# Token-major differences formed from tokens that DMAs move down one partition, in seven of eight chunks

## The diff under test

In all chunks but the last, `dif` no longer comes from flipping `eT` back. The normalised tokens go to four buffers `xnt1`, which lie in the first eight of the 24 blocks of `h` (the gate products), free between the down product of one chunk and the gate products of the next. ScalarE's queue issues DMAs that write each tile one partition lower into `dif` (112 rows, then 15 rows; the last row goes to partition 0 of the next tile's buffer, and across chunks by way of a row in HBM). VectorE then subtracts in place, `dif = xnt1 - dif`. The feature-major `eT` stays as it was; the squares on ScalarE come one block later, and the last chunk keeps its flips.

```
 def kvr(c):                                   # TensorE
     if 1 <= eb < 3:
         x1_flip(c - 1, 2 * eb - 2)
         x1_flip(c - 1, 2 * eb - 1)
-    elif 3 <= eb < 5:
-        e_flip(c - 1, 2 * eb - 6)
-        e_flip(c - 1, 2 * eb - 5)

+xnt1 = [_r(h_sb[:, 2 * j:2 * j + 2, :], "p a t -> p (a t)") for j in range(NT)]

+def token_diffs(c, j):                        # VectorE
+    t = 4 * c + j
+    e.wait_ge(sh[j], 32 * (c + 1))
+    if j > 0:
+        e.wait_ge(cr[j - 1], 16 * (c + 1))
+    elif c > 0:
+        e.wait_ge(q["row"], 16 * c)
+    else:
+        e.wait_ge(q["row0_d"], 1)
+    e.tensor_tensor(dif[:, t % 5, :], xnt1[j], dif[:, t % 5, :], ALU.subtract).then_inc(q["dif_ev"], 1)

 kv(c, 1)                                      # VectorE, kvr stage
+kv(c, 2)
 diffs(L, 0)
 diffs(L, 1)
-kv(c, 2)
+kv(c, 3)
 diffs(L, 2)
 diffs(L, 3)
-kv(c, 3)
-dif_evict(L, 0)
-dif_evict(L, 1)
 kv(c, 4)
-dif_evict(L, 2)
-dif_evict(L, 3)
+token_diffs(L, 0)
+token_diffs(L, 1)
+token_diffs(L, 2)
+token_diffs(L, 3)

+def shift(c, j):                              # ScalarE
+    t = 4 * c + j
+    if t >= 5:
+        e.wait_ge(q["num_mm"], t - 3)
+    if j == 0 and c > 0:
+        e.wait_ge(cr[3], 16 * c)
+        e.dma_start(out=dif[0:1, t % 5, :], in_=row_d).then_inc(q["row"], 16)
+    e.wait_ge(q["ap1_d"], t + 1)
+    e.dma_start(out=dif[1:113, t % 5, :], in_=xnt1[j][0:112, :]).then_inc(sh[j], 16)
+    e.dma_start(out=dif[113:128, t % 5, :], in_=xnt1[j][112:127, :]).then_inc(sh[j], 16)
+    if j < 3:
+        if t >= 4:
+            e.wait_ge(q["num_mm"], t - 2)
+        e.dma_start(out=dif[0:1, (t + 1) % 5, :], in_=xnt1[j][127:128, :]).then_inc(cr[j], 16)
+    elif c + 1 < LC:
+        if c > 0:
+            e.wait_ge(q["row"], 16 * c)
+        e.dma_start(out=row_d, in_=xnt1[j][127:128, :]).then_inc(cr[j], 16)

 if c > 0:                                     # ScalarE, kvr stage, after the tanh of block eb
+    if eb < 2:
+        shift(L, 2 * eb)
+        shift(L, 2 * eb + 1)
     if 1 <= eb < 3:
         x1_evict(L, 2 * eb - 2)
         x1_evict(L, 2 * eb - 1)
-    elif 4 <= eb < 6:
-        square(L, 2 * eb - 8)
-        square(L, 2 * eb - 7)
+    elif 5 <= eb < 7:
+        square(L, 2 * eb - 10)
+        square(L, 2 * eb - 9)
```

More of the change, by code:

```diff
@@ L80, in build_fused @@
     b_d = dram("b_d", [6, 128, 4096], BF16, "Internal")
+    row_d = dram("row", [1, D], BF16, "Internal")
     es = contextlib.ExitStack()
@@ L147, in build_fused @@
              "cl0", "cl1", "cl2", "cl3", "ld0", "ld1", "ld2", "ld3", "wb0", "wb1", "wb2", "wb3", "st0", "st1",
-             "x0_tp", "x1_tp", "e_tp", "k_mm", "v_mm", "r_mm", "gate_mm", "up_mm", "o_mm", "du_mm", "dn_mm",
+             "x0_tp", "x1_tp", "e_tp", "sh0", "sh1", "sh2", "sh3", "cr0", "cr1", "cr2", "cr3", "row", "k_mm", "v_mm", "r_mm", "gate_mm", "up_mm", "o_mm", "du_mm", "dn_mm",
              "den_mm", "dots_mm", "gw_mm", "num_mm", "f1_mm", "g_tp", "tot_mm",
@@ L152, in build_fused @@
              "dpre", "bs0_d", "bn0_d", "ap0_d", "t1_d", "x1_d", "bs1_d", "bn1_d", "ap1_d", "col_d", "kv_d",
-             "e_d", "dif_ev", "den_d", "mc_d", "rs_d", "mg_d", "gw_ev", "tg_d", "h_d", "scan_d", "wkv_d", "out_d",
+             "row0_d", "e_d", "dif_ev", "den_d", "mc_d", "rs_d", "mg_d", "gw_ev", "tg_d", "h_d", "scan_d", "wkv_d", "out_d",
              "gnrm_d", "asum_d", "scl_d", "wp_d", "wl_d",
@@ L161, in build_fused @@
     st = [q["st0"], q["st1"]]
+    sh = [q["sh%d" % j] for j in range(NT)]
+    cr = [q["cr%d" % j] for j in range(NT)]
     def unit_bf(u):
@@ L480, in x1_flip @@
                 e.wait_ge(q["x0_ev"], 4 * (c + 1) + j + 3)
[L481 to L489, removed]
+            flip(j % 2, lambda b: xnt1[j][:, b * 128:(b + 1) * 128], "x1_tp")
         def last_x1_flip(j):
@@ L520, in den @@
             e.wait_ge(q["w_a"], c + 1)
-            e.wait_ge(q["dif_ev"], 4 * c + 4)
+            e.wait_ge(q["x1_ev"], 4 * c + 4)
             o = ps[:, 5, 0:NT]
@@ L542, in dots @@
             elif i == 0:
-                e.wait_ge(q["dif_ev"], 4 * c + 4)
+                e.wait_ge(q["e_d"], 4 * c + 4)
             elif i == 1:
@@ L829, in ln0_apply @@
             elif c > 1:
-                e.wait_ge(q["x1_tp"], 4 * (c - 2) + j + 3)
+                e.wait_ge(q["x0_tp"], 4 * (c - 1) + j + 3)
             e.wait_ge(q["r0_p"], 2 * c + j // 2 + 1)
@@ L867, in ln1_apply @@
         def ln1_apply(c, j):
[L868 to L871, removed]
             if c < LC:
+                o = xnt1[j]
+                e.wait_ge(q["dn_mm"], 8 * c + 5)
                 e.wait_ge(q["r1_p"], 2 * c + j // 2 + 1)
             else:
+                o = xnt[j % 2][:]
+                if j >= 2:
+                    e.wait_ge(q["x1_tp"], 4 * c + j - 1)
+                else:
+                    e.wait_ge(q["x0_tp"], 4 * c + j + 3)
                 e.wait_ge(q["r1_p"], 2 * c + j + 1)
-            e.tensor_scalar(xnt[j % 2][:], xtile(c, j), mv1[:, j, 0:1], rstd1[:, j:j + 1],
+            e.tensor_scalar(o, xtile(c, j), mv1[:, j, 0:1], rstd1[:, j:j + 1],
                             ALU.subtract, ALU.mult).then_inc(q["ap1_d"], 1)
@@ L886, in dif_evict @@
             t = 4 * c + j
-            e.wait_ge(q["e_tp"], t + 1)
+            e.wait_ge(q["e_tp"], j + 1)
             e.tensor_copy(dif[:, t % 5, :], pt[j % 2] if c < LC else pt[1]).then_inc(q["dif_ev"], 1)
+        def token_diffs(c, j):
[5 more added lines that the diff above has]
+                e.wait_ge(q["row"], 16 * c)
+            else:
+                e.wait_ge(q["row0_d"], 1)
+            e.tensor_tensor(dif[:, t % 5, :], xnt1[j], dif[:, t % 5, :], ALU.subtract).then_inc(q["dif_ev"], 1)
         def kv(c, eb):
@@ L993, in kvr @@
                     e.tensor_copy(xn1T[:, :, XO - 1:XO], xn1T[:, :, XO + T - 1:XO + T]).then_inc(q["col_d"], 1)
+                else:
+                    e.memset(dif[0:1, 0, :], 0.0).then_inc(q["row0_d"], 1)
                 for j in range(3):
@@ L1026, in ug @@
                 e.wait_ge(q["up_mm"], n + 1)
+                if hb == 0 and 0 < c < LC:
+                    e.wait_ge(cr[3], 16 * c)
                 e.tensor_tensor(h_sb[:, hb, :], ps[:, (2 * hb + 1) % 4, :], sgt[hb % 2][:], ALU.mult
@@ L1181, in x1_evict @@
             e.copy(xn1T[:, :, a:a + 128], _r(pt[j % 2] if c < LC else pt[0], "p (i t) -> p i t", i=DB)).then_inc(q["x1_ev"], 1)
+        def shift(c, j):
[3 more added lines that the diff above has]
+            if j == 0 and c > 0:
+                e.wait_ge(cr[3], 16 * c)
+                e.dma_start(out=dif[0:1, t % 5, :], in_=row_d).then_inc(q["row"], 16)
[10 more added lines that the diff above has]
+                e.dma_start(out=row_d, in_=xnt1[j][127:128, :]).then_inc(cr[j], 16)
         def square(c, j):
```

## What the kernel has to compute

```
x = L0_attn_x                                    # [8, 4096, 1024] f32
xn = layernorm(x)
s = wkv_recurrence(xn @ Wk.T, xn @ Wv.T, sigmoid(xn @ Wr.T)) @ Wo.T
g = silu((silu(xn @ wg.T) * (xn @ wu.T)) @ wd.T) # hidden 3072
x = x + s * g

xn = layernorm(x)
diffs = xn[:, 1:, :] - xn[:, :-1, :]             # token minus the token before it
# for each token: its 8 latest differences, each normalised; each one is also
# compared with 512 guidance rows (softmax) and mixed 0.6 : 0.4 with what that picks;
# the mean of the 8, weighted by position and tanh(2 * |difference|), is s
s = windows(diffs, guidance)
g = silu(xn @ (ternary(W) * scale).T)
x = x + s * g
```

## The kernel as it stood

| what | before |
|---|---|
| time, median of 3 runs | 1815.01 us (1814.96 to 1906.83) |
| profiled execution: time, span of the slowest core | 1814.65 us, 1812.2 us |
| spans of the eight cores | 1806.0 to 1812.2 us |
| granted TensorE clock, by core | 0.995 to 0.998 |
| busy: PE, PEld, DVE, ACT, POOL | 97%, 46%, 40%, 29%, 12% |
| chain that ended last | PE 93%, DMA 4%, DVE 1%, issue 1% |
| DMA share in 40 slices, first 20 (tenths) | 8999 8897 8778 7767 6685 |
| longest waits of PE | L460 for xnt L832 18.5 us, L660 for sgt L1283 7.4 us, L660 for ring 3.6 us |

### One profiled run, no edit

How to read it: one execution, slowest core, us unless ns; L and a number is a source line. 1 busy time by engine, 2 the same in 40 slices (tenths; PEclk the granted TensorE clock), 3 DMA queues, 4 the chain that set the end, 5 groups by cost and what they waited for, 6 DMA issues and landing times.

```text
span 1812.2 us, 25453 instructions; the slowest of 8 cores (1806.0 to 1812.2 us)
## 1 busy us (share of the span) xinstructions
PE 1766.4 (97%) x8898; PEld 825.0 (46%) x8898; DVE 725.6 (40%) x1253; ACT 516.6 (29%) x773; POOL 222.3 (12%) x466
## 2 busy tenths in 40 slices
PE   5998999999999999999999999999999999999996
PEld 2443444444444444444444444444444444544443
DVE  2363635433353433534335334352244423354143
ACT  2332233222423223232233223332233222332222
POOL 1101121121101111101101110101010010101020
PEclk9999999999999999999999999999999999999998
DMA  8999889787787767668565664443443443434401
GB/s 155 208 199 197 157 164 192 167 176 168 157 204 170 177 173 167 164 187 185 164 175 158 191 186 164 140 142 138 163 140 129 150 165 132 168 107 151 163 1 47
DMA packets 48218, 287.14 MB, mean 158 GB/s; under 512 B 5728, under 2 KB 6112, under 8 KB 25056
## 3 DMA queue, kind: packets, MB, share of 16 engines
q1 hardware_dynamic: 33840, 190.08, 31.2%
q0 software_dynamic: 14112, 95.43, 31.1%
q10 hardware_dynamic: 144, 0.03, 0.0%
HBM read 336.90 MB, written 44.04 MB: 210 GB/s over the span
## 4 chain that ended last, share of the span: by engine, by line
PE 93%; DMA 4%; DVE 1%; issue 1%; ACT 0%; POOL 0%; DVEq 0%; SPq 0%; POOLq 0%; ACTq 0%
PE ps L660 35%; PE ps L631 18%; PE ps L722 16%; PE ps L570 6%; PE ps L707 5%; PE ps L613 3%; PE ps L549 3%; PE ps L460 2%; DMA ring<-w_gu 2%; PE ps L758 2%; DMA tg<-wlT 1%; PE ps L608 1%; PE ps L745 1%; PE ps L604 1%; DMA xa<-x 0%
## 5 line engine op out<-in xcount | busy, mean ns | idle before, releaser
L660 PE MATMUL ps<-xn0T,ring 128*128 128x512 bf16 x3072 | 686.1, 380 | 11.1 <-ACT sgt L1283 7.4
L660 PEld LDWEIGHTS ps<-xn0T,ring 128*128 128x128 bf16 x3072 | 299.3, 98 | 368.7 <-issue 16.6
L631 PE MATMUL ps<-xn0T,ring 128*128 128x512 bf16 x1536 | 339.4, 381 | 1.4 <-ACT xn0T L1173 1.4
L1027 DVE TENSOR_TENSOR h<-ps,sgt 128x512 bf16<-128x512 f32 x192 | 132.6, 691 | 484.3 <-PE ps L660 384.3
L722 PE MATMUL ps<-ring,h 128*128 128x512 bf16 x1344 | 294.6, 379 | 0.0
L1283 ACT ACTIVATE sgt<-ps 128x512 bf16<-128x512 f32 x192 | 114.6, 597 | 459.0 <-PE ps L660 458.6
L631 PEld LDWEIGHTS ps<-xn0T,ring 128*128 128x128 bf16 x1536 | 149.5, 98 | 177.6 <-issue 4.4
L722 PEld LDWEIGHTS ps<-ring,h 128*128 128x128 bf16 x1344 | 130.7, 98 | 153.6
L570 PE MATMUL ps<-wl_tern,xn1T 128*128 128x512 bf16 x512 | 115.7, 379 | 1.8 <-ACT trs L1224 1.8
L893 DVE TENSOR_TENSOR kvs<-ps,kc 128x512 bf16<-128x512 f32 x64 | 44.2, 690 | 150.6 <-PE ps L631 150.6
L707 PE MATMUL ps<-ring,trs 128*128 128x512 bf16 x448 | 99.0, 379 | 0.0
(11 more groups left out here) (177 smaller groups left out, 1306.8 us busy)
## 6 DMA issues: line engine op xcount, KB each, us to landing
ring<-b_gu SPq DMA_DIRECT2D x54, 1024.0 KB, 5.7
ring<-w_gu POOLq DMA_DIRECT2D x42, 1024.0 KB, 13.0
ring<-b_kvr SPq DMA_DIRECT2D x36, 768.0 KB, 4.7
ring<-w_d POOLq DMA_DIRECT2D x24, 1024.0 KB, 10.8
ring<-b_d SPq DMA_DIRECT2D x22, 1024.0 KB, 5.4
ring<-w_kvr POOLq DMA_DIRECT2D x28, 768.0 KB, 9.4
out<-tg SPq DMA_DIRECT2D x30, 512.0 KB, 7.0
b_gu<-ring SPq DMA_DIRECT2D x12, 1024.0 KB, 9.9
```

What stands on the lines that cost most here:

```text
L631: m = e.matmul(ps[:, KVR_BANKS[n % 6], :], wv[:, k, i, :], xn0T[:, i, :], start=(i == 0), stop=(i == DB - 1))
L660: m = e.matmul(ps[:, (2 * hb + k) % 4, :], wv[:, hb % 2, k, i, :], xn0T[:, i, :], start=(i == 0), stop=(i == DB - 1))
L1027: e.tensor_tensor(h_sb[:, hb, :], ps[:, (2 * hb + 1) % 4, :], sgt[hb % 2][:], ALU.mult).then_inc(q["h_d"], 1)
```

## Forecast, written ahead of the run

TensorE, busy for 97% of the span, was taken to bound the kernel where the change acts. 1815 - 12.6 for the flips + 2 for stalls and later weights gave about 1804 us, 1799 to 1815 in 8 of 10 cases.

## On the chip

The edit hardly moved the run time (-0.3%).

| what | before | after |
|---|---|---|
| time, median of 9 runs each | 1814.96 us | 1809.48 us |
| ratio of undisturbed runs, 95% interval | 1 | 0.997, 0.996 to 0.998 |
| profiled execution: time, span of the slowest core | 1814.65 us, 1812.2 us | 1810.97 us, 1808.1 us |
| spans of the eight cores | 1806.0 to 1812.2 us | 1795.9 to 1808.1 us |
| granted TensorE clock, by core | 0.995 to 0.998 | 0.994 to 0.997 |

The kernel is 5.5 us faster; 10.5 to 11 us were forecast.

What follows compares the result with a forecast made beforehand.

Steps and rivals of the forecast that it cites:

- What leaves TensorE's list: In kvr, 28 flips of differences leave TensorE: fourteen pairs at 0.90 us, 12.6 us, all on the path.
- What is added: Off TensorE: about 1 MB of 2 KB packets per chunk and some eleven DMA issues on ScalarE, idle for much of kvr.
- 2 us in all were allowed: Allowance added to the time for stalls in the first three chunks and for weights that arrive later.
- Landing and traffic: Shifts landing before VectorE needs them in kvr: ample time in late chunks, tight in the first three.
- 13 us to land: From the last tile normalised, about 236 us, to VectorE wanting its shifted copy; a 768 KB write-back lands in 7.9 us.
- the way to lose: In cast chunks shift packets wait behind cast packets; VectorE and weights some 8 us late in three chunks, ending near 1826 us.

## Afterwards

### Why the prediction was right in its direction and wrong in its size

**What leaves TensorE's list: right.** The forecast was 12.6 us, 14 pairs of flips at 0.90 us. The stage where they ran went from 45.01 to 43.23 us where nothing disturbs it, 12.5 us over seven chunks, and with the shifts left out altogether the kernel took 1802.07 us against 1814.12 us.

**What is added: the step that failed.** The forecast said that the eleven or so DMA issues of a chunk (12 or 13 in the trace) fall on ScalarE, "which idles for much of each kvr block", and gave them no price. 2 us in all were allowed, for late data and late weights. What counted was not ScalarE's idle share but its order. It runs its list in order, and the issue of a shift held the list for 0.5 to 1.7 us on core 1. The change puts six issues ahead of the copies that empty the PSUM banks of the first two flipped tiles, so in chunk 1 these copies started 5 us later, and TensorE waited for the banks before it could flip tiles 2 and 3. This is the main cause of the missing gain, and it is shown: with the copies put ahead of the shifts and nothing else changed, the kernel took 1802.06 us, the same as with no shifts at all (1802.07), and TensorE's waits for these copies were gone on every core.

The issue time and the loss in each chunk, core 1 of the changed kernel (time of all shift issues in a chunk's `kvr`, and what the stage took over 43.23 us, its length without any wait):

| chunk | 1 | 2 | 3 | 4 | 5 | 6 | 7 |
|---|---|---|---|---|---|---|---|
| issues, us | 9.5 | 9.3 | 10.5 | 8.1 | 7.9 | 8.3 | 7.5 |
| excess, us | 1.50 | 1.34 | 4.34 | 0.63 | 0.28 | 0.60 | 0.00 |

That is 8.7 us on this core, 4.7 us by the medians of the cores, and 12.0 us on core 5. The time is the slowest core's, so the measured 7 us (12.5 less 5.5) lies between. The issue time alone does not set the loss: chunk 3 also holds the lower clock that comes next, and with the copies put first the same issues cost nothing.

**A second loss that the forecast did not have: the clock.** Chunk 3 on core 1 lost more than its wait. TensorE's timeline there:

```profile
678.27 0.61 PE L465 MATMUL ps<-identb,h 128*128 128x128 bf16 x8 [2.04 <-ACT xn1T L1194]
679.19 0.83 PE L465 MATMUL ps<-identb,h 128*128 128x128 bf16 x8 [0.31 <-ACT xn1T L1194]
```

and busy time by engine, granted clock, DMA share and GB/s of three stretches around it:

```profile
675.00:679.40 4.40, 2.05 (x18) 1.09 (x17) 0.00 (x0) 2.28 (x3) 0.64 (x1) 1.00 0.69 276
679.40:682.80 3.40, 3.40 (x16) 1.48 (x13) 1.91 (x3) 2.46 (x4) 0.00 (x0) 0.50 0.80 141
682.80:690.00 7.20, 7.20 (x35) 3.31 (x34) 1.91 (x3) 1.77 (x3) 0.73 (x2) 1.00 0.42 72
```

TensorE was busy for 2.05 of 4.40 us, and then the granted clock was 0.50 (1.2 instead of 2.4 GHz) for 3.4 us: 1.7 us more, on top of 2.35 us of waits. Core 5 had two such stretches, in chunks 2 and 3. Shorter waits, of 0.71 to 0.88 us in chunks 1 and 2 of core 1, brought none. Waits and clock together made the sum of the seven `kvr` stages 306.5 to 314.6 us by core, where it was 315.1 us on every core before. This added to the spread of the eight cores' spans, 12 us after and 6 us before, and the slowest core gained less than the typical one. With the copies first they lie between 1792.8 and 1799.8 us.

**Landing and traffic: right that they cost little, in part by luck.** The forecast gave the last shift 13 us to land, from a write-back that took 7.9 us, and named as the way to lose three chunks with VectorE some 8 us late. On core 1 the large shifts took 4.4 to 4.8 us to land at the median, but the last one of chunk 1 took 18.1 us (16.6 to 18.8 us on the eight cores), more than the 13 us. VectorE waited once, 2.88 us, and its next product still came before TensorE needed the bank. This slack, which the forecast had not sized, was there; the slack on ScalarE was not. Of the 2 us that were allowed nothing was needed: with the copies first the shifts cost nothing that can be measured.

### What to carry to other kernels

When DMAs are put on a compute engine's queue, price each issue like an instruction of that engine, and look at what stands behind it in that engine's list, not at its idle share: here 5 us of issues ahead of two PSUM copies cost more than half of the gain, and the same issues behind them cost nothing. Moving them to a queue with no arithmetic is not free either, if that queue feeds something with a deadline: with SyncE issuing the shifts, a write-back of weights behind them landed some 4 us later in chunk 1, and TensorE waited some 5 us for weights on four cores. Here the time is that of the slowest of eight cores, and three waits of TensorE of some 2 us were charged twice, by the wait and by the clock after it.

### What the runs showed of the hardware that was not expected

How long ScalarE's queue took for one issue did not follow the size. The changed kernel's two large shifts of a tile, 15 rows (30 KB) and then 112 rows (224 KB), on core 1, with shortest, median and longest issue in ns:

```profile
L1206 ACTq DMA_DIRECT2D dif<-h x28: 844/845/1688, 229.2 to 1548.0; - x28
```

```profile
L1205 ACTq DMA_DIRECT2D dif<-h x28: 518/524/1186, 228.6 to 1547.4; - x28
```

The issue of the small one took 0.32 us longer at the median. A single row (2 KB) had a median of 0.54 us, nearly that of 112 rows. The Trainium skill ("DMA: Bandwidth & Descriptors", Issuing engines are not separate DMA queues) calls the sequencer's time to start a DMA "usually small relative to the DMA itself". For one DMA the trace agrees, 0.5 to 0.8 us against 4.4 to 4.8 us to landing; for the twelve or thirteen of a chunk it was 7.3 to 10.9 us on an engine with other work, and the time went by that. Both kinds of issue also stretched to about twice their shortest at times, as the rows show; why was not tried.
